# One q table swapped by transfers, turned weights read from PSUM, and h through DRAM

**Profiler page.** One profiled execution on the slowest core, in us unless ns is written; L12 is line 12 of the kernel. 1 busy time (PEld: TensorE's weight loads), 2 busy tenths in 40 slices (PEclk: granted clock), 3 DMA queues, 4 the chain that ended last, 5 costly groups with the idle time before them and its releaser, 6 DMA issues.

```text
span 379.8 us, 6702 instructions; the slowest of 8 cores (374.4 to 379.8 us)
## 1 busy us (share of the span) xinstructions
PE 342.9 (90%) x2656; PEld 305.2 (80%) x2656; DVE 250.4 (66%) x384; ACT 211.3 (56%) x395; POOL 78.1 (21%) x98
## 2 busy tenths in 40 slices
PE   7673755699989999999999999999999999969996
PEld 6641654588989989989989989989989987758985
DVE  6959750842767856866865865874883867996512
ACT  3868830241767746755764863863873757734410
POOL 0700362000122302301301301301301312162000
PEclk9856589599999999999999999999999999998888
DMA  7900153727353473473463464364364444752003
GB/s 159 304 9 0 22 50 51 245 86 223 110 175 111 161 218 115 166 230 106 154 225 121 132 225 143 114 218 151 130 205 133 145 129 139 243 162 83 39 0 111
DMA packets 18607, 52.63 MB, mean 139 GB/s; under 512 B 4624, under 2 KB 6032, under 8 KB 18576
## 3 DMA queue, kind: packets, MB, share of 16 engines
q1 hardware_dynamic: 17808, 51.66, 44.1%
q0 software_dynamic: 768, 0.55, 1.1%
HBM read 50.08 MB, written 1.05 MB: 135 GB/s over the span
## 4 chain that ended last, share of the span: by engine, by line
PE 83%; DVE 7%; ACT 3%; issue 2%; SPq 2%; DMA 2%; POOL 0%; DVEq 0%
PE acc L726 12%; PE acc L728 12%; PE acc L727 12%; PE proj L726 11%; PE proj L727 11%; PE proj L728 11%; PE score L821 4%; DVE lt L343 2%; PE res L545 2%; PE turn L830 2%; SPq L234 2%; PE turn L726 1%; DMA decays<-in_decays 1%; PE turn L728 1%; PE turn L727 1%
## 5 line engine op out<-in xcount | busy, mean ns | idle before, releaser
L1043 DVE TENSOR_TENSOR wl<-raw,wh 128x1024 fp32r<-128x1024 f32 x87 | 107.3, 1247 | 24.2 <-ACT wh L907 24.1
L907 ACT ACTIVATE wh<-raw 128x1024 fp32r<-128x1024 f32 x88 | 91.6, 1057 | 35.3 <-PE acc L728 32.7
L726 PE MATMUL proj<-xh,wh 128*128 128x256 f32 x336 | 97.2, 289 | 0.0
L727 PE MATMUL proj<-xl,wh 128*128 128x256 f32 x336 | 94.8, 282 | 0.0
L728 PE MATMUL proj<-xh,wl 128*128 128x256 f32 x336 | 94.8, 282 | 0.0
L727 PEld LDWEIGHTS proj<-xl,wh 128*128 128x128 f32 x336 | 63.9, 190 | 0.4
L726 PEld LDWEIGHTS proj<-xh,wh 128*128 128x128 f32 x336 | 63.8, 190 | 0.4
L728 PEld LDWEIGHTS proj<-xh,wl 128*128 128x128 f32 x336 | 63.8, 190 | 0.0
L951 ACT ACTIVATE prob<-prob,stat 128x128 f32<-128x128 f32 x64 | 25.0, 391 | 53.9 <-DVE stat L1114 53.9
L689 POOL TENSOR_TENSOR rot<-rot,sin 128x256 f32<-128x256 f32 x40 | 32.5, 813 | 91.0 <-ACT rot L945 90.8
L726 PE MATMUL acc<-wh,oh 128*128 128x512 f32 x128 | 50.3, 393 | 0.0
(11 more groups left out here) (173 smaller groups left out, 491.6 us busy)
## 6 DMA issues: line engine op xcount, KB each, us to landing
raw<-in_stream SPq DMA_DIRECT2D x92, 512.0 KB, 4.4
out<-h SPq DMA_DIRECT2D x3, 256.0 KB, 2.0
h<-hx SPq DMA_DIRECT2D x16, 32.0 KB
h<-hx POOLq DMA_DIRECT2D x16, 32.0 KB, 4.5
bias<-in_bias SPq DMA_DIRECT2D x1, 512.0 KB, 5.3
steps<-in_steps SPq DMA_DIRECT2D x1, 448.0 KB, 5.3
out<-h SPq DMA_DIRECT2D x2, 128.0 KB, 1.9
decays<-in_decays SPq DMA_DIRECT2D x1, 160.0 KB, 3.8
```

What stands on the lines that cost most here:

```text
L726: mm(out, wah, bh, start=start, stop=False)
L727: mm(out, wah, bl, start=False, stop=False)
L907: nc.scalar.activation(dst, src, ACT.Copy).then_inc(done, 1)
L1043: v.tensor_tensor(dst, src, hi.bitcast(F32), ALU.subtract).then_inc(done, 1)
```

**Starting point.**

- median of 3 runs: 379.48 us (377.48 to 379.81)
- profiled execution, its own time: 381.58 us
- its span on the slowest core (core 7): 379.8 us
- spans of the cores: 374.4 to 379.8 us
- TensorE busy: 342.9 us (90%)
- VectorE, ScalarE, GpSimd busy: 250.4, 211.3, 78.1 us
- mean granted TensorE clock, core 7: 0.927
- granted clock in 20-28, 38-43 and 66-72 us: 0.50, 0.50, 0.54
- `weights` written (the last operation starts at 21.90 and takes 0.28 us): 22.2 us
- each of the two products of q with its magnitude on VectorE: 2.29 us
- last row of `h` landed: 66.1 us

**Computes.**

```python
# 1. state-space front: H=128 rows s, N=64 states, length 1024, one set of coefficients x per channel
dtA = A * dt[:, None]                          # A = -exp(inv_A_real) + 1j * A_imag, dt = exp(log_dt)
Cc = B * C * (exp(dtA) - 1) / A                # C = x[channel, s, n]: 16 channels
h = 2 * real(sum_n Cc[c, s, n] * exp(dtA[s, n] * l))     # 16 x 128 x 1024
# 2. attention: 32 heads of 128, 8 key/value heads, rotary, causal
h = h + attention(layernorm(h)) @ wo.T
# 3. one dense layer with 16 low-rank experts
h = h + layernorm(h) @ W.T + bias + low_rank(layernorm(h))
```

**Change tried.** The q table is computed once, cosine and sine halves on 64 partitions each, and two pairs of transfers write the copy with the halves exchanged; the signs move into the weights. The weights are turned after the first pair of row jobs, and VectorE reads them straight from PSUM. Chunks 0 to 6 of `h` go to a DRAM tensor in one transfer each and come back in one transfer each, issued two chunks later; the last chunk goes directly, two transfers from SyncE and two from ScalarE. The four early weight splits move from the middle of the Exp stage to between the last chunk copies, with a fourth low part on VectorE there. Warm-up matmuls are put into the rates stage.

```diff
-STEP_COLS = BANK + 2 * P
+STEP_COLS = BANK + P
...
 QMAG_JOB = 0
 Q_JOB = QMAG_JOB + 2
-ROW_JOB = Q_JOB + 4
+ROW_JOB = Q_JOB + 2
 MAG_JOB = ROW_JOB + NCHK
 LEFTS = 2
-TURN_AT = 4
+TURN_AT = 0
 NMAG = 4
 RESULT_FROM, COPY_FROM = 4, 4
-EARLY_HIGH, EARLY_LOW = 4, 3
-WARM = (12, 10, 20)
+EARLY_SPLITS = 4
+WARM = (12, 10, 8, 4, 24)
+DIRECT = NCHK - 1
...
+        pq = turn_ps[:].rearrange("q (i c s) -> q i c s", i=2, c=BPC)
...
-            for k in range(NCHK):
+            for i in range(LEFTS):
+                sp.wait_ge(qsc_ready, i + 1)
+                for half in range(2):
+                    rows, others = slice(64 * half, 64 * half + 64), slice(64 - 64 * half, 128 - 64 * half)
+                    sp.dma_start(qsc[rows, 1, part(i)].rearrange("q s a -> q (s a)"),
+                                 qsc[others, 0, part(i)].rearrange("q s a -> q (s a)")).then_inc(q_swapped[i], 16)
+
+
+            def load(k):
+                sp.wait_ge(kept.h_out[k], 16)
+                s = slice(k * CS, (k + 1) * CS)
+                sp.dma_start(kept.h[s].rearrange("s c l -> s (c l)"),
+                             h_dram[s].rearrange("s ca p -> s (ca p)")).then_inc(kept.h_in, 16)
+
+            for k in range(DIRECT):
                 sp.wait_ge(h_read, k + 1)
-                for gl in range(CG // 2):
-                    sp.dma_start(h_rows(k, gl), hx[:, k, gl * NP:(gl + 1) * NP]).then_inc(kept.h_in, 16)
+                rows = h_dram[k * CS:(k + 1) * CS].rearrange("(g s) ca p -> (s ca) g p", s=S4)
+                sp.dma_start(rows, hx[:, k].rearrange("q (g p) -> q g p", p=NP)).then_inc(kept.h_out[k], 16)
+                if k >= 2:
+                    load(k - 2)
+            sp.wait_ge(h_read, NCHK)
+            for gl in range(CG // 2):
+                sp.dma_start(h_rows(DIRECT, gl), hx[:, DIRECT, gl * NP:(gl + 1) * NP]).then_inc(kept.h_in, 16)
+            for k in range(DIRECT - 2, DIRECT):
+                load(k)
...
-            dve.wait_ge(job_read, Q_JOB + 2)
-            v.tensor_tensor(qsc[:, 0], qsc[:, 0], qmag[:], ALU.mult).then_inc(qsc_ready, 1)
...
-            for i, half in ((0, slice(0, N)), (1, slice(N, 2 * N))):
-                v.tensor_tensor(weights[:, i, :, half], w4[:, 0], w4[:, 1], ALU.subtract)
-            v.tensor_tensor(weights[:, 0, :, N:2 * N], w4[:, 2], w4[:, 3], ALU.add)
-            v.scalar_tensor_tensor(weights[:, 1, :, 0:N], w4[:, 2], -1.0, w4[:, 3],
-                                   ALU.mult, ALU.subtract).then_inc(weights_ready, 1)
-
-
-            dve.wait_ge(job_read, Q_JOB + 4)
-            v.tensor_tensor(qsc[:, 1], qsc[:, 1], qmag[:], ALU.mult).then_inc(qsc_ready, 1)
-            dve.wait_ge(qsc_ready, 2)
-
-
-            dve.wait_ge(w_copied, 1)
-            for part in range(LEFTS):
-                s = slice(part * SEQ // LEFTS, (part + 1) * SEQ // LEFTS)
-                for i in range(2):
-                    last = v.tensor_tensor(by_channel(lt[:, i, s]), per_step(1 - i, s), per_channel(i, s), ALU.mult)
-                last.then_inc(lt_ready, 1)
+            v.tensor_tensor(weights[:, 0, :, 0:N], w4[:, 0], w4[:, 1], ALU.subtract)
+            v.tensor_tensor(weights[:, 0, :, N:2 * N], w4[:, 1], w4[:, 0], ALU.subtract)
+            v.tensor_tensor(weights[:, 1, :, 0:N], w4[:, 2], w4[:, 3], ALU.add)
+            v.tensor_tensor(weights[:, 1, :, N:2 * N], w4[:, 2], w4[:, 3], ALU.add).then_inc(weights_ready, 1)
+
+
+            dve.wait_ge(job_read, Q_JOB + 2)
+            for i in range(LEFTS):
+                v.tensor_tensor(qsc[:, 0, part(i)], qsc[:, 0, part(i)], qmag[:, part(i)], ALU.mult).then_inc(qsc_ready, 1)
+            dve.wait_ge(qsc_ready, LEFTS)
+
+
+            dve.wait_ge(w_turned, 1)
+            for i in range(2):
+                for j in range(LEFTS):
+                    s = part(j)
+                    if i == 1:
+                        dve.wait_ge(q_swapped[j], 32)
+                    last = v.tensor_tensor(by_channel(lt[:, i, s]), per_step(i, s), per_channel(i, s), ALU.mult)
+                    if i == 1:
+                        last.then_inc(lt_ready, 1)
             for k in range(NCHK):
                 dve.wait_ge(job_read, MAG_JOB + k + 1)
                 v.tensor_tensor(waves[:, k], mag[:, k % NMAG], waves[:, k], ALU.mult).then_inc(row_ready, 1)
-            for i in range(EARLY_LOW):
+            for i in range(EARLY_SPLITS):
...
-            for k in range(NCHK):
-                pool.wait_ge(h_read, k + 1)
-                for gl in range(CG // 2, CG):
-                    pool.dma_start(h_rows(k, gl), hx[:, k, gl * NP:(gl + 1) * NP]).then_inc(kept.h_in_pool, 16)
...
-            for m in range(4):
-                n = Q_JOB + m
+            for n in range(Q_JOB, Q_JOB + 2):
                 act.wait_ge(job_ready, n + 1)
-                a(q_part(qsc[:, m // 2], m % 2), q_bank(n), ACT.Sin,
-                  scale=TWO_PI_LOW if m >= 2 else -TWO_PI_LOW).then_inc(job_read, 1)
+                a(q_part(qsc[:, 0], n % 2), q_bank(n), ACT.Sin, scale=TWO_PI_LOW).then_inc(job_read, 1)
             for k in range(NCHK):
                 n = ROW_JOB + k
                 act.wait_ge(job_ready, n + 1)
                 a(waves[:, k], pair_ps[n % NPAIR][:].rearrange("q z x -> q (z x)"), ACT.Sin,
                   scale=TWO_PI_LOW).then_inc(job_read, 1)
-                if k == TURN_AT:
-                    act.wait_ge(w_turned, 1)
-                    a(pq[:].rearrange("q i c s -> q (i c s)"), turn_ps[:], ACT.Copy).then_inc(w_copied, 1)
 
 
             for k in range(NCHK):
...
                 if k >= NMAG:
                     act.wait_ge(row_ready, k - NMAG + 1)
                 a(mag[:, k % NMAG], pair_ps[n % NPAIR][:].rearrange("q z x -> q (z x)"), ACT.Exp).then_inc(job_read, 1)
-                if k == NMAG - 1:
-
-                    act.wait_ge(lt_ready, LEFTS)
-                    for i in range(EARLY_HIGH):
-                        act.wait_ge(kept.raw_in[i], 16)
-                        a(kept.wh[:, i, :], raw[:, i, :], ACT.Copy).then_inc(kept.w_hi, 1)
                 if k >= COPY_FROM:
                     chunk_copy(k - COPY_FROM)
             act.wait_ge(kept.in_const, 48)
             a(kept.scratch[:], kept.ident[:, 0:1], ACT.Sqrt)
-            for k in range(NCHK - COPY_FROM, NCHK):
+            for i, k in enumerate(range(NCHK - COPY_FROM, NCHK)):
                 chunk_copy(k)
+                if k == DIRECT:
+
+                    act.wait_ge(h_read, NCHK)
+                    for gl in range(CG // 2, CG):
+                        act.dma_start(h_rows(k, gl), hx[:, k, gl * NP:(gl + 1) * NP]).then_inc(kept.h_in, 16)
+                if i < EARLY_SPLITS:
+                    act.wait_ge(kept.raw_in[i], 16)
+                    a(kept.wh[:, i, :], raw[:, i, :], ACT.Copy).then_inc(kept.w_hi, 1)
 
         @block.tensor
         def _(pe):
...
-                pe.wait_ge(lt_ready, k * LEFTS // NCHK + 1)
+                pe.wait_ge(lt_ready, LEFTS)
...
-            q_turns(0, cols_s)
-            q_turns(2, cols_c)
+            q_turns()
             for k in range(0, NCHK, 2):
                 row_turns(k)
                 if k == TURN_AT:
...
                     turn_weights()
             for k in range(0, NCHK, 2):
                 row_rates(k)
+                if k == 2:
+                    warm(WARM[2], kept.ident[:], res_ps[0][:, 0:P])
+                if k == 4:
+                    warm(WARM[3], kept.ident[:], res_ps[0][:, 0:P])
                 if k >= RESULT_FROM:
                     result((k - RESULT_FROM) // 2)
             for k in range((NCHK - RESULT_FROM) // 2, NCHK):
                 result(k)
-            warm(WARM[2], kept.ident[:], pair_ps[0][:, 0, 0:P])
+            warm(WARM[4], kept.ident[:], pair_ps[0][:, 0, 0:P])
 
     return emit
...
-            weights(3)
...
+    h_dram = nc.dram_tensor("h_rows", (SEQ, CA, NP), F32, kind="Internal").ap()
```

More of the change, by code:

```diff
@@ L111, in __init__, with s4d @@
         self.raw_in = [sem(f"raw_in{i}") for i in range(NRAW)]
-        self.in_const, self.h_in, self.h_in_pool = sem("in_const"), sem("h_in"), sem("h_in_pool")
+        self.in_const, self.h_in = sem("in_const"), sem("h_in")
+        self.h_out = [sem(f"h_out{k}") for k in range(DIRECT)]
         self.w_hi, self.w_lo = sem("w_hi"), sem("w_lo")
         self.wh = self.wl = None
-def s4d(nc, ins, kept, ctx, early):
+def s4d(nc, ins, kept, ctx, early, h_dram):
     raw, lora_w = kept.raw, kept.lora_w
@@ L152, in s4d @@
     weights = sb("weights", [P, 2, BPC, 2 * N])
-    pq = sb("pq", [P, 2, BPC, SEQ])
     qsc, qmag = sb("qsc", [P, 2, SEQ, NA]), sb("qmag", [P, SEQ, NA])
@@ L169, in s4d @@
     square_ready, inverse_ready, f_ready = sem("square_ready"), sem("inverse_ready"), sem("f_ready")
-    weights_ready, w_turned, w_copied = sem("weights_ready"), sem("w_turned"), sem("w_copied")
-    qsc_ready, lt_ready = sem("qsc_ready"), sem("lt_ready")
+    weights_ready, w_turned = sem("weights_ready"), sem("w_turned")
```

(30 more changed lines are left out.)

**Forecast.** The prediction took the chain of waits from `lt` through result matmuls and `h` transfers to landing (66.1 us) as the bound, with later work unchanged; landing about 6.5 us earlier gave 379.5 - 6.5 = 373 us, range 367 to 379.

**Outcome.** Run time went down by 0.81%.

The changed kernel takes 376.1 us (median of 7 runs, 375.6 to 376.58), where the kernel before took 379.81 us in the runs beside it; the ratio is 0.9919, 95% interval 0.9896 to 0.9942. It is 3.1 us faster (0.0081 x 379.8), about half of what was forecast. Runs above 400 us are disturbed ones, in which some cores show a lower granted clock, and are left out of every ratio.

What follows compares the result with a forecast made beforehand.

Steps and rivals of the forecast that it cites:

- The table starts near 22.2 and ends near 31: Front of the chain: left-hand table `lt`, before at 28.7 us and 8.9 us long, would end about 6.5 us earlier.
- Sin and Exp stay where they are: Front: the early turn holds TensorE back in the row jobs, so Exp still starts from 33 us.
- The splits leave the middle of Exp and that lets the results come sooner: Exp stage: four weight splits (3.9 us) leave it; row products start at once instead of at 37.6 us.
- The first result matmuls follow near 37, the last copy ends near 51: Result stage: first matmuls near 37 rather than 38.9 us, last copy of `h` near 51 instead of 57.7, gaining 6 to 7.
- The transfers trail the last copy as before, and landing moves with it: Tail: transfers trailed the last copy of `h` by 8.4 us before; landing was forecast near 59 to 60 us.
- Seven stores need about 20 us, by the queue's pace in its last 4.2 us: Tail: one queue alone moved 730 pieces in 4.2 us; seven stores make 3,584, starting near 40 us, plus loads.
- The way to 393 us, stores at the old pace of the queue: Rival in the tail: stores take 41 us from 40, landing near 80; chance of slower by over 1% 0.11.

**Why the prediction was half right.**

The forecast was 373 us, 6.5 us less; the changed kernel took 376.1 us, 3.1 us less by the ratio. The main cause of the measured gain is that the last chunk of `h` is copied out 2.8 us earlier (55.2 against 57.9 us, means of the eight cores), because the left-hand table `lt` is ready earlier and the four weight splits no longer stand in the Exp stage. With the splits moved alone the kernel took 377.52 us (ratio to the kernel before 0.9947); with the early table and the new transfers, the splits left where they were and no warm-up in the rates stage, 376.74 us (0.9943); with both moves and no such warm-up 373.65 us (0.9862). The main cause of its being 3 us and not over 5 is the warm-up matmuls that the change put into the rates stage, a block of eight and one of four: with them taken out the kernel took 373.65 us instead of 376.1, 2.5 us less (2.2 us by the ratios, as the two were timed in different batches).

- **The table starts near 22.2 and ends near 31.** Right: 22.30 to 31.18. Reading the turned weights from PSUM cost nothing (8.88 us against 8.90), and the swapped copy came in time.
- **Sin and Exp stay where they are.** Right: Exp at 32.91 against 32.95 us.
- **The splits leave the middle of Exp and that lets the results come sooner.** Right: put back there, they cost 3.1 us (376.74 against 373.65).
- **The first result matmuls follow near 37, the last copy ends near 51.** This step failed. It listed what leaves the path and put at nothing the eight and four warm-up matmuls that the diff adds. In program order the eight stand ahead of a rates job that Exp waits for, and the four ahead of the first result. The eight held TensorE for 3.78 us, at a granted clock of 0.50 (1.2 GHz) from 34 to 38 us; the first result started at 39.9 and the last copy ended at 55.2. Without them the two were 36.2 and 51.7. For a kernel without warm-up the forecast was thus near, partly by luck: the first result came 0.8 us sooner than forecast, and the stage behind it took 15.5 us where 14 were forecast.
- **TensorE's own stops between results.** The forecast stage length, 14 us from 37 to 51, had no separate term for them. They took 5.2 us in the changed kernel. When all stores of `h` were held back until the last copy they took 3.2 us, and the last copy came at 52.4: by that one run the stores moving beside the results cost 2.8 us of the stage, part of it through a lower clock.
- **The transfers trail the last copy as before, and landing moves with it.** Right in size: 8.3 us against 8.0. The landing was forecast at 59 to 60; the norm that waits for it started at 63.5, and at 60.2 without the warm-up. The DRAM path was neither gain nor loss that can be measured: 376.52 us with the old transfers in the changed kernel, and a ratio of 0.9985 [0.9964, 1.0006] with the new ones alone in the kernel before.
- **Seven stores need about 20 us, by the queue's pace in its last 4.2 us.** That term was too long, and that it led to the same 60 us was luck. The pace came from a stretch in which the queue kept the 16 engines only 22% busy. With all stores held back until the last copy at 52.4 us, the seven stores and the seven loads together were down before the norm started at 67.9, 15.5 us later.
- **The way to 393 us, stores at the old pace of the queue.** It did not happen: a store of 512 pieces landed in 3.3 us (median), and seven of them kept up with the copies.

The Trainium skill, page "DMA: Bandwidth & Descriptors", section "Rules for kernel authors", advises to coalesce many small transfers into a large one, as under 64 KB one pays mostly overhead. Here four 32 KB transfers a chunk became one of 128 KB to DRAM and one back, and the time did not change beyond its interval (0.9964 to 1.0006). Whether the second trip gave back what the smaller number saved was not separated.

**What to carry to other kernels.**

Cost every instruction that a diff adds to an in-order engine, the ones that compute nothing too: read from the timeline what stands behind them in program order and whether an operand for it is already there. Before a warm-up is added, see that the engine would idle there anyway; here a block of eight warm-up matmuls ahead of a ready job, with four more behind it, cost 2.5 us, though the first result ran in 1.10 us instead of 1.93. When work is moved to start earlier, look for the next thing that ends the wait, and take away both.

**What the runs showed of the hardware.**

- In the stretch of very short result matmuls TensorE stood twice on every core with nothing awaited that the profile shows, 1.1 to 3.7 us each time. Between the two stops 127 matmuls and 127 weight loads were recorded in 1.99 us, at the full clock. All sixteen stops of the changed kernel end 1.2 to 1.7 us after the end of a 16 KB instruction fetch, and the sixteen in the kernel with its stores held back 1.3 to 1.6 us after one. That the engine waits for its instructions there is inferred from this timing; nothing was run that changed the number of instructions.
- Such a fetch shares the DMA engines with the kernel's own transfers. Over the eight cores the fetches before the stops lasted 0.9 to 1.4 us (mean 1.07) with quiet queues and 0.9 to 2.2 us (mean 1.51) beside the stores, and the second also started about 1.1 us later behind TensorE's restart.
- After the second stop the clock was at its lower level for part of the last results on six of eight cores (0.77 to 0.83 as the mean of 46 to 56 us; 3.10 us for two chunks on the slowest core). Two cores that had stood 3.44 and 3.17 us stayed at 1.00 and took 1.89 us, so the length of the stop alone does not decide it. With the stores held back all eight stayed at 1.00.
